# Two of three bfloat16 parts of q and k: made by VectorE in place of GpSimd

## What was changed

GpSimd's function for the middle and low parts goes, and VectorE does the same two operations directly behind its own subtraction, after it has reported the PSUM bank as taken. VectorE's wait for GpSimd ahead of qk_rest goes as well. What VectorE does next now waits for the low part.

```diff
-            def split_rest(b, i):
-
-                times = 2 * (b - 1) + i
-                pool.wait_ge(thirds_made, THIRD_OPS * (times + 1))
-                nc.gpsimd.tensor_copy(qk_thirds[:, i, 1], qk_rest[:]).then_inc(rest_split, 1)
-                pool.wait_ge(rest_split, THIRD_OPS * times + 1)
-                nc.gpsimd.tensor_tensor(qk_thirds[:, i, 2], qk_rest[:], qk_thirds[:, i, 1], ALU.subtract).then_inc(rest_split, 1)
-
...
-                    if name in ("q0", "k0") and b > 0:
-                        split_rest(b, "qk".index(name[0]))
-                    elif name == "v_move":
+                    if name == "v_move":
...
                         nc.vector.tensor_copy(qk_thirds[:, i, 0], ps).then_inc(thirds_made, 1)
-                        wait(dve, rest_split, THIRD_OPS * times)
                         dve.wait_ge(thirds_made, THIRD_OPS * times + 1)
                         nc.vector.tensor_tensor(qk_rest[:], ps, qk_thirds[:, i, 0], ALU.subtract).then_inc(thirds_made, 1)
                         dve.wait_ge(thirds_made, THIRD_OPS * (times + 1))
                         dve.sem_inc(job_taken, 1)
-                        last[:] = thirds_made, THIRD_OPS * (times + 1)
+                        nc.vector.tensor_copy(qk_thirds[:, i, 1], qk_rest[:]).then_inc(rest_split, 1)
+                        dve.wait_ge(rest_split, THIRD_OPS * times + 1)
+                        nc.vector.tensor_tensor(qk_thirds[:, i, 2], qk_rest[:], qk_thirds[:, i, 1], ALU.subtract).then_inc(rest_split, 1)
+                        last[:] = rest_split, THIRD_OPS * (times + 1)
```

## The program it belongs to

```python
xn = _layernorm(x)
x = x + L0_attn(xn) + L0_ffn(xn)     # differential attention; linear on 6-bit-quantised x and weight
xn = _layernorm(x)
x = x + L1_attn(xn) + L1_ffn(xn)     # rotary attention; 256 -> 512 -> 512 -> 128 with +1/-1 weights

# layer 0 attention: head size 4, two softmax maps per head
a1, a2 = softmax(q1 @ k1.T * scale), softmax(q2 @ k2.T * scale)
o = a1 @ v - lam * (a2 @ v)
o = o * rsqrt(mean(o * o) + 1e-5) * subln_w * (1 - LAMBDA_INIT)
out = o @ W_proj + b_proj
```

## Where the time went without the edit

| | before |
|---|---|
| time, median of 3 runs (lowest to highest) | 824.66 us (824.35 to 825.26) |
| profiled execution: time, span | 823.92 us, 822.0 us |
| TensorE matmul busy | 749.1 us (91%) |
| ScalarE busy | 760.8 us (93%) |
| VectorE busy | 550.6 us (67%) |
| GpSimd busy | 64.0 us (8%) |
| GpSimd L722, the cast, x14 | 603 / 609 / 611 ns (min / median / max) |
| GpSimd L724, the subtraction, x14 | 1164 / 1479 / 1484 ns |
| VectorE L1289, the cast from PSUM, x14 | 691 / 692 / 693 ns |
| granted TensorE clock, mean | 0.996 |

### Its profile

One profiled execution on the slowest core, in us unless ns is written; L12 is line 12 of the kernel. 1 busy time (PEld: TensorE's weight loads), 2 busy tenths in 40 slices (PEclk: granted clock), 3 DMA queues, 4 the chain that ended last, 5 costly groups with the idle time before them and its releaser, 6 DMA issues.

```text
span 822.0 us, 17919 instructions
## 1 busy us (share of the span) xinstructions
PE 749.1 (91%) x6751; PEld 244.5 (30%) x6751; DVE 550.6 (67%) x1186; ACT 760.8 (93%) x856; POOL 64.0 (8%) x84
## 2 busy tenths in 40 slices
PE   8888889999999899998999999999998789999997
PEld 6222222332322223232332223232232222323332
DVE  7887886667784587666685766846877376377322
ACT  3999899999999999999999999999988799899996
POOL 4111100000020100101011010101001000000000
PEclk9999999999999999999999999999999999999999
DMA  3817336302535025430265114460253402402500
GB/s 105 182 41 178 76 95 177 95 2 77 143 74 134 14 78 142 115 93 22 109 137 140 33 53 133 94 162 9 96 129 88 119 2 106 102 1 79 142 14 14
DMA packets 45933, 73.99 MB, mean 90 GB/s; under 512 B 7344, under 2 KB 23344, under 8 KB 45712
## 3 DMA queue, kind: packets, MB, share of 16 engines
q1 hardware_dynamic: 44032, 67.21, 32.0%
q0 software_dynamic: 1744, 5.44, 2.1%
q10 hardware_dynamic: 64, 0.10, 0.0%
HBM read 36.84 MB, written 35.65 MB: 88 GB/s over the span
## 4 chain that ended last, share of the span: by engine, by line
PE 56%; ACT 22%; DVE 11%; issue 8%; DMA 1%; SPq 1%; DVEq 0%; POOL 0%; ACTq 0%
PE ps_pv L1004 23%; ACT probs L823 21%; PE ps_s L985 13%; PE ps_misc L848 7%; PE ps_misc L844 7%; PE ps_misc L849 5%; PE ps_misc L837 2%; DVE pv_sb L1535 1%; ACT ff_out L775 1%; SPq L510 0%; DVE stat L1078 0%; DMA thirds_dram<-qk_thirds 0%; DMA k_ab<-thirds_dram 0%; DVE xn L1116 0%; DVE qk_thirds L1289 0%
## 5 line engine op out<-in xcount | busy, mean ns | idle before, releaser
L823 ACT ACTIVATE probs<-ps_s 128x1024 f32<-128x1024 f32 x768 | 724.5, 1055 | 29.2 <-PE ps_s L985 28.3
L1004 PE MATMUL ps_pv<-probs,v_aug 128*32 128x512 f32 x3072 | 409.8, 605 | 9.0 <-ACT probs L823 4.5
L985 PE MATMUL ps_s<-q_ab,k_ab 32*128 32x512 bf16 x896 | 88.6, 385 | 27.9 <-ACT probs L823 24.6
L985 PE MATMUL ps_s<-q_c,k_c 32*128 32x512 f32 (+1 forms) x640 | 80.9, 494 | 21.5 <-ACT probs L823 20.1
L1004 PEld LDWEIGHTS ps_pv<-probs,v_aug 128*32 128x32 f32 x3072 | 61.3, 108 | 100.5 <-issue 76.7
L848 PE MATMUL ps_misc<-h_hi,k_w 128*128 128x512 f32 x192 | 87.8, 457 | 0.4 <-DVE tmp L1299 0.3
L1239 DVE CAST h_hi<-ff_out 128x512 fp32r<-128x512 f32 x64 | 27.3, 427 | 89.2 <-ACT ff_out L775 85.7
L849 PE MATMUL ps_misc<-h_lo,k_w 128*128 128x512 f32 x192 | 75.8, 395 | 0.0
L985 PEld LDWEIGHTS ps_s<-q_ab,k_ab 32*128 32x128 bf16 x896 | 22.7, 91 | 165.0 <-ACT probs L823 136.3
L1535 DVE STREAM_TRANSPOSE pv_sb<-ps_pv 128x512 f32<-128x512 f32 x48 | 34.4, 717 | 54.0 <-PE ps_pv L1004 52.0
L985 PEld LDWEIGHTS ps_s<-q_c,k_c 32*128 32x128 f32 (+1 forms) x640 | 30.7, 181 | 120.6 <-ACT probs L823 99.1
(11 more groups left out here) (167 smaller groups left out, 595.2 us busy)
## 6 DMA issues: line engine op xcount, KB each, us to landing
parts_dram<-qk_parts SPq DMA_DIRECT2D x38, 256.0 KB, 3.2
parts_dram<-qk_parts SPq DMA_DIRECT2D x16, 512.0 KB, 2.8
q_c<-parts_dram SPq DMA_DIRECT2D x32, 256.0 KB, 5.1
k_c<-parts_dram SPq DMA_DIRECT2D x32, 256.0 KB, 7.2
thirds_dram<-qk_thirds SPq DMA_DIRECT2D x42, 192.0 KB, 2.8
q_ab<-thirds_dram SPq DMA_DIRECT2D x56, 128.0 KB, 3.0
k_ab<-thirds_dram SPq DMA_DIRECT2D x56, 128.0 KB, 3.3
thirds_dram<-qk_thirds SPq DMA_DIRECT2D x28, 128.0 KB, 2.7
```

Of the source, the lines that this page charges most:

```text
L823: nc.scalar.activation(probs[:, U.slot(s), 2 * half:2 * half + 2], ps_s[:, 2 * pair:2 * pair + 2], ACT.Exp, bias=0.0 if U.first else -SCAL ...
L985: ins = nc.tensor.matmul(ps_s[:, bank, :], k[row:row + n, slot, c * P:(c + 1) * P], q[row:row + n, slot, :], start=True, stop=True)
L1004: ins = nc.tensor.matmul(ps_pv[32 * j:32 * j + 32, :], v_aug[:, U.v, c, a:a + 32], probs[:, U.slot(s), j, :], start=c == 0 and not odd, st ...
```

## Expected

The prediction took TensorE (busy 91%) and ScalarE (93%), alternating on scores and exponentials, to set the pace. It summed +1.25 - 0.8 + 0.1 to about +0.5 us on 824.66, so 825.1 us, between 823.7 and 826.7.

## Timing with the edit

The edit hardly moved the run time (-0.13%).

The kernel after takes 823.54 us (median of 20 runs, 822.84 to 824.39), the kernel before 824.6 us (20 runs, 822.8 to 826.43). The ratio is 0.9987, 95% interval 0.9981 to 0.9993: 1.1 us faster, between 0.6 and 1.6 us. The runs also scatter less: 1.6 us from lowest to highest, where those of before scatter 3.6 us.

What follows compares the result with a forecast made beforehand.

Steps and rivals of the forecast that it cites:

- most of VectorE's new work is paid back: At most of the 14 pairs: a pair costs VectorE 1.25 us, the next operations, no longer stretched, repay 1.2 us.
- the loss at sequence 2: Behind k of sequence 2: transposition repays nothing, so TensorE's 1.34 us idle for the projection grows by about 1.25 us.
- k_ab comes about 0.8 us sooner: At k of sequence 7: VectorE ends the subtraction near 631.0 instead of 631.88 us; about 0.8 us is gained.
- 0.1 us for sequence 1: At sequence 1: q pair delays k without repayment, parts end 0.1 to 0.3 us later, small k_ab wait: 0.1 us lost.
- +1.25 - 0.8 + 0.1: Whole kernel: projection wait at sequence 2, gain at sequence 7 and loss at sequence 1 sum to about +0.5 us.

## Looking back

### Why the prediction missed

**Main cause.** The change gains at one place, ahead of the first scores of sequence 7, where TensorE waits for k_ab, and more than half of that gain is clock. In the kernel before TensorE stood still for 3.03 us there and then ran at half clock from 648.1 to 651.5 us, which cost 1.37 us against the trace of the kernel after. With the change k_ab lands 0.7 us sooner, TensorE stands still for 1.52 us and keeps its full clock. With 23 idle transpositions (their result is overwritten) put into that wait of the kernel before and nothing else changed, the kernel took 823.45 us beside 824.63 (ratio 0.9987, 0.9977 to 0.9996): no data came sooner, and 1.1 us was gained by the clock alone. By the Trainium skill, TensorE: Matmul & The Clock Gate, section "What's actually happening", "the default state is throttled, and activity releases the throttle"; the run with idle transpositions agrees: TensorE was busy for 2.67 us of the wait, and its clock stayed at full from 643 to 655 us. At the k pair of sequence 2, where TensorE's wait for a projection grew by 1.0 us, the change gives part of this gain back.

**What was right: most of VectorE's new work is paid back.** The prediction put a pair at 1.25 us and counted on 1.2 us of relief, since VectorE's operations beside GpSimd's were stretched. A pair takes 0.43 + 0.69 us, operations of 0.81 and 1.27 us behind the q pair of sequence 7 fell to 0.43 each (the row that the prediction gave for 0.43 us is of another line, but these two lines take 0.43 us as well at 141.88 and 142.35 us of the trace before), and VectorE became only 2.4 us busier for 15.7 us of new work. Between 110.65 and 617.57 us of the trace before, the distance between the two kernels stayed at 2.1 us: the loop neither gained nor lost. The Trainium skill, GPSIMD Engine Reference, section "Key points", has GpSimd contend with VectorE instructions that are in a two-port mode or have two inputs in SBUF; the trace agrees for one with two inputs (in the kernel before, the addition of the bias, L1528, took 1.07 us beside GpSimd and 0.69 us elsewhere), shows the one-input operations of 0.43 us stretched as well, whose mode it does not show, and left a transposition with one input at its 0.71 us.

**What was right: the loss at sequence 2.** The prediction added 1.25 us to TensorE's wait for the projection of sequence 0, as the transposition behind that pair repays nothing. The wait grew from 1.34 to 2.34 us, and with that pair alone on VectorE the kernel took 826.09 us beside 824.63, 1.1 us slower. Only the size was 0.25 us too high, or 0.06 us by the run with that pair alone, in whose trace the wait grew by 1.19 us.

**What was right: k_ab comes about 0.8 us sooner.** The prediction took this from the end of the k pair of sequence 7, for which its own rows give 0.9 us (631.88 less 630.97). The writes of k_ab's parts started 0.8 us earlier than the distance of the two traces would have them, and it landed 0.7 us sooner. VectorE stood still for 0.5 us ahead of that pair's cast of the middle part in the profiled execution of after, which I cannot explain; with sequence 7 alone on VectorE it did not, and there it landed some 1.2 us sooner.

**What was off: 0.1 us for sequence 1.** The prediction expected a small wait for k_ab there. Neither trace has one, and the distance between them was 0.27 us at 53.51 and 0.28 us at 98.33 us of the trace before, so its pairs cost nothing.

**The step that failed.** The sum took each wait for its length, "about 0.8 us is gained" at sequence 7 and 1.25 us lost at sequence 2, and stopped there: +1.25 - 0.8 + 0.1. It had no term for the clock behind the waits. The trace of the kernel before showed a wait of 3.03 us and, behind it, matmuls of 1.94 us that take 1.07 us elsewhere, and the prediction used only the first. With the measured terms the sum is +1.0 for the projection, -0.7 for k_ab and -1.1 for the clock behind it (the run with idle transpositions), -0.8 us; the kernels took -1.1 us (0.6 to 1.6).

**How the wait became short.** It shrank by 1.51 us, twice what k_ab's earlier arrival gives. The other half is a new wait ahead of it: VectorE emptied ps_pv at 634.05 us, behind the k pair, and TensorE waited 1.56 us for that at 634.92. This cost nothing, as k_ab set the end, but it moved TensorE's work closer to it. With sequence 7 alone on VectorE the wait for k_ab was 1.28 us (and the new one ahead of it 1.25 us), the clock held, and the kernel took 822.46 us beside 825.16, 2.7 us faster.

**What stays open.** The longer projection wait brings a clock loss of its own, which came to 0.9 us in the profiled execution (2.14 - 0.28 us of distance, less the 1.0 us of the wait). How many of the timed runs have it can't be told, since without a trace a run leaves only its mean clock. If all had it, the sum above would be +0.1 us, which lies outside the measured interval, so it must be missing in many or repaid there. The mean clock points that way: the profiled execution of after has the lowest of its 20 runs (0.991, median 0.9945), and that of before a higher one (0.996) than most of 25 other runs of it (median 0.994). So the two traces show more clock loss after, and less before, than a typical run has. The two halves, -2.7 us (sequence 7) and +1.0 us (sequences 1 to 6), give -1.7 us for the whole, which took -1.1 us; the intervals overlap, and the difference is left unexplained.

### What to carry to other kernels

Where TensorE stands still for some microseconds, read the granted clock and the length of the same matmuls behind the wait: this wait cost its 3.0 us and 1.1 to 1.4 us of clock more, and 2.2 to 2.3 us in two other profiles, where the half clock lasted twice as long. Shortening it earned part of the first and the second, and filling it with useless work earned the second alone. Before moving work from GpSimd to VectorE, look pair by pair at what VectorE does next: 13 of 14 places repaid the work or had slack for it, and the one where a transposition on TensorE's path came next cost 1.1 us. Here it should pay to leave that pair on GpSimd: this was not tried, but with sequence 7 alone on VectorE the kernel was 2.7 us faster.

### What the runs showed of the hardware

- In the profiled executions, whether the clock fell went with how long TensorE stood still. At the waits for k_ab and for the projection it fell in the profiled executions with 3.03, 3.31, 3.23, 2.34, 2.49 and 2.53 us, and held at 1.52, 1.28, 1.85, 0.61 and 1.34 us. This is no sure rule. Three of 48 runs of the kernel before have a mean clock of 0.999, though the one half-clock stretch from 648.1 to 651.5 us alone takes 0.002 off, so in these the clock must have held at every wait that was as long. In the profile after it fell at 39.3 us behind a wait of 0.65 us, and with sequence 7 alone on VectorE it fell at 106.2 us behind one of 1.60 us, where other executions with the same wait held it.
- A half-clock stretch does not cost the same everywhere. The one at 648.1 us cost 1.37 us and stayed. With sequences 1 to 6 on VectorE, and with k of sequence 2 alone on it, it lasted until 654.5 and 654.6 us in the profile. There the distance to the trace of before grew by another 0.8 and 0.9 us, from the first scores at 648.78 and 648.57 us to the ScalarE instruction that starts at 651.85 us in before. The one at 39.3 us in the profile after delayed ScalarE by 1.14 us, of which 0.87 us was made up by 53.78 us: TensorE's wait of 1.12 us for VectorE ahead of 52.35 us in before was 0.26 us in after.
- The loss differs from run to run, seemingly by chance. Of 25 runs of the kernel before on one chip, the three with a mean clock of 0.997 or more have a median of 823.61 us, the 15 with 0.994 or less one of 825.49 us. The change took away much of that scatter, 3.6 to 1.6 us, as did the idle transpositions, 4.1 to 1.4 us.
- 12 idle transpositions of 128x128 float32 took 1.47 us and 23 took 2.67 us, 0.12 us each, though each has a duration of 0.27 us in the profile: they start 0.11 us apart and overlap.
